# A fused decoder layer: projection bias as fp32 matmuls ahead of the tokens, a load in two parts, a new order of work

## What was changed

The bias becomes one row of fp32. For each unit a one-row fp32 product starts the accumulation, and the two token products follow it; the high and low parts of the bias and their two steps are gone. The load of part 1's weights and tile 1's tokens becomes two loads, one behind the other in the same queue. The lists of all engines are put in a new order, and the fillers ahead of the first load go from 35 to 21, with 6 more behind the first unit. The core of the diff:

```diff
 
         first = sb("first", [P, C * P + C * PART + NT * 2 * DH])
-        second = sb("second", [P, C * PART + C * P])
+        second = sb("second", [P, C * PART])
+        third = sb("third", [P, C * P])
         ctx_pack = sb("ctx_pack", [P, C * 2 * S2 + 2 * C * D + 6 + 1])
         early = sb("early", [P, 3 * D + 1 + NT * D])
         proj = sb("proj", [P, 3 * C * D])
         late = sb("late", [P, 4 * D + C * (D + E)])
-        xT = [by_chunk(first[:, 0:C * P], P), by_chunk(second[:, C * PART:], P)]
-        w_part = [by_chunk(first[:, C * P:C * (P + PART)], PART), by_chunk(second[:, 0:C * PART], PART)]
+        xT = [by_chunk(first[:, 0:C * P], P), by_chunk(third[:, :], P)]
+        w_part = [by_chunk(first[:, C * P:C * (P + PART)], PART), by_chunk(second[:, :], PART)]
         rope = by_chunk(first[:, C * (P + PART):], 2 * DH)
         ctxT = by_chunk(ctx_pack[:, 0:C * 2 * S2], 2 * S2)
         _c0 = C * 2 * S2
...
@@ -269,6 +267,7 @@
         def _(sp):
             sp.dma_start(first[:, :], first_d).then_inc(qkv_in[0], 16)
             sp.dma_start(second[:, :], second_d).then_inc(qkv_in[1], 16)
+            sp.dma_start(third[:, :], third_d).then_inc(qkv_in[2], 16)
             sp.dma_start(ctx_pack[:, :], ctx_d).then_inc(ctx_in, 16)
             sp.dma_start(early[:, :], early_d).then_inc(early_in, 16)
             sp.dma_start(proj[:, :], proj_d).then_inc(proj_in, 16)
...
                                base=0, pattern=[[0, R], [-1, P]], channel_multiplier=1).then_inc(masks_set, 1)
             turned(0, 0)
             turned(0, 1)
+            keep_v(0)
             turned(1, 0)
             turned(1, 1)
-            x_plus_bias()
+            keep_v(1)
             causal(0)
             causal(1)
+            x_plus_bias()
             causal(2)
             causal(3)
-            keep_v(0)
-            keep_v(1)
+            causal(4)
+            causal(5)
             xbo_low(0)
-            causal(4)
-            expert_low(0)
-            xbo_low(1)
-            causal(5)
+            down_low(0)
             causal(6)
             causal(7)
-            down_low(0)
             inverse_root("r1", 0)
+            expert_low(0)
             down_low(1)
             down_low(2)
+            xbo_low(1)
+            inverse_root("r1", 1)
+            expert_low(1)
+            down_low(3)
             plus_beta(x1_beta, x1, "x_beta", 0, x1_done, x1b_done)
-            down_low(3)
+            plus_beta(x1_beta, x1, "x_beta", 1, x1_done, x1b_done)
             down_low(4)
-            down_low(5)
-            expert_low(1)
-            down_low(6)
-            inverse_root("r1", 1)
-            plus_beta(x1_beta, x1, "x_beta", 1, x1_done, x1b_done)
-            down_low(7)
             inverse_root("delta", 0)
             inverse_root("r2", 0)
             plus_beta(x2_beta, x2, "f_beta", 0, x2_done, x2b_done)
             inverse_root("delta", 1)
             inverse_root("r2", 1)
+            plus_beta(x2_beta, x2, "f_beta", 1, x2_done, x2b_done)
             square_low_p(0, 0)
+            down_low(5)
+            down_low(6)
             square_low_p(0, 1)
             square_low_p(0, 2)
...
                         last._wait_ge(done, t + 1)
                 return last
 
+            def bias_rows(t, part):
+                if t == 0 and part == 0:
+                    pe.wait_ge(ones_k_set, 1)
+                bias = nc.tensor.matmul(qkv_banks[t][part][:, 0:PART], ones_k[:, :],
+                                        bias_w[:, part * PART:(part + 1) * PART], start=True, stop=False)
+                if t == 0 and part == 0:
+                    bias._wait_ge(bias_in, 16)
+
             def project_qkv(t, part):
-                out_ap = qkv_banks[t][part][:, 0:PART]
                 for c in range(C):
-                    tokens = nc.tensor.matmul(out_ap, xT[t][:, c, :], w_part[part][:, c, :], start=(c == 0),
-                                              stop=False)
-                    if t == 0 and c == 0:
+                    tokens = nc.tensor.matmul(qkv_banks[t][part][:, 0:PART], xT[t][:, c, :], w_part[part][:, c, :],
+                                              start=False, stop=(c == C - 1))
+                    if c == 0 and t == 0:
                         tokens._wait_ge(qkv_in[part], 16)
-                bias = nc.tensor.matmul(out_ap, ones_k[:, :], bias_r[:, part * PART:(part + 1) * PART],
-                                        start=False, stop=True)
-                if t == 0 and part == 0:
-                    bias._wait_ge(bias_lo_done, 1)
-                bias.then_inc(qkv_done, 1)
+                    if c == 0 and t == 1 and part == 0:
+                        tokens._wait_ge(qkv_in[2], 16)
+                tokens.then_inc(qkv_done, 1)
 
             def project_ctx():
 
@@ -702,43 +708,48 @@
                 if quarter == 3:
                     last.then_inc(down_done, 1)
 
-            keep_warm(35, warm_set)
+            keep_warm(21, warm_set)
+            bias_rows(0, 0)
             project_qkv(0, 0)
+            bias_rows(0, 1)
+            bias_rows(1, 0)
+            keep_warm(6)
             project_qkv(0, 1)
+            bias_rows(1, 1)
             project_qkv(1, 0)
             project_qkv(1, 1)
+            turn_q(0, 0)
             turn_k(0)
-            turn_q(0, 0)
-            turn_q(0, 1)
             project_ctx()
             scores_for_max(0)
+            turn_q(0, 1)
             scores_for_max(1)
             turn_q(1, 0)
             turn_k(1)
             scores_for_max(2)
             turn_q(1, 1)
+            scores_for_max(3)
             turn_q_max(0, 0)
-            scores_for_max(3)
             scores_for_max(4)
             scores_for_max(5)
             scores_for_max(6)
+            scores(0)
             turn_q_max(0, 1)
-            scores(0)
             scores_for_max(7)
+            scores(1)
             scores_for_max(8)
-            scores(1)
+            scores_for_max(9)
             scores(2)
             turn_q_max(1, 0)
-            scores_for_max(9)
+            scores_for_max(10)
             scores(3)
-            scores_for_max(10)
+            scores_for_max(11)
             scores(4)
-            scores_for_max(11)
             pe.wait_ge(vbd_done, 1)
             pe.wait_ge(kbd_done, 1)
             scores(5)
+            turn_q_max(1, 1)
             scores(6)
-            turn_q_max(1, 1)
             scores(7)
             sums(0, 0)
             values(0, 0)
...
             project_out(0, 1)
             sums(1, 1)
             values(1, 1)
+            turn_x1(0)
             sums(1, 0)
-            turn_x1(0)
-            values(1, 0)
             project_xq(0, 0)
             project_xq(0, 1)
+            values(1, 0)
             cross_scores(0, 0)
             cross_scores(0, 1)
             cross_scores(0, 2)
...
             ffn_up(0, 0)
             ffn_up(0, 1)
             turn_x2(1)
             expert(0)
+            ffn_up(1, 0)
+            ffn_up(1, 1)
             ffn_down_hi(0, 0)
             ffn_down_lo(0, 0)
             ffn_down_hi(0, 1)
             ffn_down_hi(0, 2)
             ffn_down_hi(0, 3)
+            ffn_down_hi(1, 0)
             ffn_down_lo(0, 1)
             ffn_down_lo(0, 2)
             ffn_down_lo(0, 3)
-            ffn_up(1, 0)
-            ffn_up(1, 1)
-            ffn_down_hi(1, 0)
+            expert(1)
             ffn_down_hi(1, 1)
-            expert(1)
             ffn_down_lo(1, 0)
             ffn_down_hi(1, 2)
             ffn_down_hi(1, 3)
...
                 copy(moe[:, t, :], bank_s2[t][:, 0:D + E])._wait_ge(moe_done, t + 1).then_inc(moe_kept, 1)
 
             act.dma_start(bias_w[:, :], b_qkv).then_inc(bias_in, 16)
-            bias_high()
-            prime()
             keep_qkv(0, 0)
+            split_k_hi(0)
+            split_hi(0, 0)
             keep_qkv(0, 1)
-            split_hi(0, 0)
-            split_k_hi(0)
             keep_qkv(1, 0)
-            split_hi(0, 1)
             keep_qkv(1, 1)
             keep_q(0, 0)
-            keep_q(0, 1)
             keep_k(0)
             split_k_hi(1)
+            split_hi(0, 1)
             split_hi(1, 0)
+            keep_ctx_keys()
+            keep_q(0, 1)
             split_hi(1, 1)
-            bo_high()
             keep_k(1)
             keep_q(1, 0)
-            xbo_high(0)
             keep_q(1, 1)
-            expert_high()
             keep_q_max(0, 0)
-            keep_ctx_keys()
+            exps(0)
             keep_q_max(0, 1)
-            exps(0)
             exps(1)
             exps(2)
             keep_q_max(1, 0)
-            xbo_high(1)
             exps(3)
             exps(4)
             exps(5)
+            keep_q_max(1, 1)
             exps(6)
-            keep_q_max(1, 1)
+            xbo_high(0)
+            expert_high()
             down_high(0)
-            down_high(1)
             exps(7)
             exps(8)
             exps(9)
+            down_high(1)
```

(109 more changed lines are left out.)

## The program it belongs to

```python
# per sequence: x is 256 x 256 fp32, ctx is 64 x 256; 16 heads of 16, 4 key heads
q, k, v = x @ Wq + bq, x @ Wk + bk, x @ Wv + bv          # 256 + 64 + 64 columns
q, k = rope(q), rope(k)
w = softmax(q @ k.T / 4 + causal_bias)
x = layernorm(x + (w @ v) @ Wo + bo)
# cross attention: 16 heads, clipped and masked scores, 64 keys
d = rs * (softmax(clip(scores(x @ xWq.T + xbq, ctx @ xWk.T + xbk))) @ (ctx @ xWv.T + xbv) @ xWo.T + xbo)
x = layernorm(x + layernorm(d) * gamma + beta)
# feed-forward: 256 -> 1024 -> 256, and an expert product weighted by the top two gate logits
y = square(relu(x @ up_w)) @ down_w + (x @ expert_weight) * top2(x @ gate_w).sum()
x = layernorm(x + layernorm(y) * f_gamma + f_beta)
```

## The kernel as it stood

| quantity | value |
|---|---|
| median of 3 runs | 72.72 us (72.48 to 73.64) |
| profiled execution: its own time | 72.57 us |
| span in the profile, slowest core | 70.9 us (cores 70.4 to 70.9) |
| TensorE matmul busy | 59.5 us, 84% |
| VectorE busy | 50.6 us, 71% |
| ScalarE busy | 32.5 us, 46% |
| GpSimd busy | 31.4 us, 44% |
| DMA rate in slices 3 to 5 (3.5 to 8.9 us) | 253, 224, 238 GB/s |

### One profiled run, no edit

One profiled execution on the slowest core, in us unless ns is written; L12 is line 12 of the kernel. 1 busy time (PEld: TensorE's weight loads), 2 busy tenths in 40 slices (PEclk: granted clock), 3 DMA queues, 4 the chain that ended last, 5 costly groups with the idle time before them and its releaser, 6 DMA issues.

```text
span 70.9 us, 1534 instructions; the slowest of 8 cores (70.4 to 70.9 us)
## 1 busy us (share of the span) xinstructions
PE 59.5 (84%) x545; PEld 46.8 (66%) x545; DVE 50.6 (71%) x138; ACT 32.5 (46%) x79; POOL 31.4 (44%) x60
## 2 busy tenths in 40 slices
PE   2993899999989999999799998798999989994000
PEld 2991669797647564664595597677979989993000
DVE  2658099996997709466739958995869968794850
ACT  0631166949999997804263223302289004740000
POOL 5903025600019697989935623160338953001530
PEclk9999999999999999999999999999999999999995
DMA  0599899999991000000000000000000000000012
GB/s 0 153 253 224 238 372 323 301 338 323 342 342 46 0 0 0 0 14 0 0 0 0 0 9 0 0 0 0 9 0 0 0 0 0 0 0 0 0 46 102
DMA packets 1491, 6.08 MB, mean 86 GB/s; under 512 B 171, under 2 KB 460, under 8 KB 1228
## 3 DMA queue, kind: packets, MB, share of 16 engines
q1 hardware_dynamic: 1440, 5.94, 26.7%
q10 hardware_dynamic: 44, 0.05, 0.3%
HBM read 5.73 MB, written 0.26 MB: 85 GB/s over the span
## 4 chain that ended last, share of the span: by engine, by line
PE 51%; DVE 13%; ACT 9%; DMA 8%; issue 7%; POOL 7%; POOLq 1%; SPq 1%
DMA second<-second_dram 8%; PE tile_b L536 4%; PE tile_a L536 4%; PE bank_s L527 4%; PE tile_b L570 4%; POOL h_lo L334 4%; DVE sx L1105 3%; ACT qT L816 3%; PE tile_a L687 3%; PE tile_b L674 3%; PE tile_a L674 3%; PE bank_s L430 2%; DVE bn L1064 2%; DVE xrec L1113 2%; PE tile_a L695 2%
## 5 line engine op out<-in xcount | busy, mean ns | idle before, releaser
L323 POOL TENSOR_SCALAR_AFFINE_SELECT probs<-probs 128x512 f32<-128x512 f32 x8 | 5.0, 634 | 8.7 <-ACT probs L874 8.7
L315 POOL TENSOR_TENSOR rstd_r<-mv_r,neghalf 128x1 f32<-128x1 f32 x6 | 3.4, 572 | 11.4 <-DVE mv_r L1071 11.4
L413 PE MATMUL bank_warm<-warm 128*128 128x128 bf16 x73 | 6.5, 254 | 1.4 <-DVE warm L1198 1.4
L413 PEld LDWEIGHTS bank_warm<-warm 128*128 128x128 bf16 x73 | 5.5, 117 | 2.0 <-DVE warm L1198 1.4
L334 POOL TENSOR_TENSOR wdn_lo<-wdn,wdn_hi 128x256 fp32r<-128x256 f32 x8 | 5.7, 728 | 1.9 <-ACT wdn_hi L816 1.9
L874 ACT ACTIVATE probs<-bank_s 128x512 f32<-128x512 f32 x10 | 5.6, 605 | 0.3 <-PE bank_s L527 0.3
L1109 DVE RECIPROCAL rec<-tile_b 128x128 f32<-128x128 f32 x4 | 3.5, 926 | 2.9 <-PE tile_b L536 2.9
L1058 DVE TENSOR_REDUCE q_stk<-tile_b 128x2 fp32r<-128x512 f32 (+1 forms) x6 | 4.1, 691 | 0.9 <-PE tile_b L508 0.9
L527 PE MATMUL bank_s<-qT,kz 128*128 128x512 f32 x10 | 4.4, 455 | 0.3 <-ACT probs L874 0.3
L304 POOL TENSOR_TENSOR rot_s<-qk,first 128x96 f32<-128x96 f32 (+1 forms) x4 | 1.7, 417 | 6.2 <-ACT qk L816 6.2
L1133 DVE TENSOR_TENSOR probs<-probs 128x256 f32<-128x256 f32 x8 | 4.0, 556 | 0.5 <-ACT probs L891 0.4
(11 more groups left out here) (189 smaller groups left out, 176.3 us busy)
## 6 DMA issues: line engine op xcount, KB each, us to landing
wup<-up_dram SPq DMA_DIRECT2D x1, 1024.0 KB, 16.2
wdn<-down_dram SPq DMA_DIRECT2D x1, 1024.0 KB, 18.2
late<-late_dram SPq DMA_DIRECT2D x1, 776.0 KB, 13.1
proj<-proj_dram SPq DMA_DIRECT2D x1, 768.0 KB, 11.5
ctx_pack<-ctx_dram SPq DMA_DIRECT2D x1, 643.5 KB, 8.0
early<-early_dram SPq DMA_DIRECT2D x1, 640.5 KB, 9.5
first<-first_dram SPq DMA_DIRECT2D x1, 352.0 KB, 3.6
second<-second_dram SPq DMA_DIRECT2D x1, 320.0 KB, 5.8
```

Source lines behind the costliest of these rows:

```text
L315: pool.tensor_tensor(rstd[name][:, t:t + 1], mv[name][:, t, 1:2], neghalf[:, :], ALU.pow)._wait_ge(mv_done[name], t + 1).then_inc(rstd_don ...
L323: pool.affine_select(out=tile, in_=tile, compare_op=ALU.is_ge, fill=0.0, base=0, pattern=[[0, R], [1, P]], channel_multiplier=-1)._wait_ge ...
L413: filler = nc.tensor.matmul(bank_warm[:, 0:P], warm[:, :], warm[:, :], start=True, stop=True)
```

## Timing with the edit

New time over old: 1.064, so slower.

The kernel after takes 77.23 us (median of 10 runs, 76.86 to 77.59) against 72.66 us before: a ratio of 1.064, 95% interval 1.061 to 1.067. The forecast was 70.3 us, 69.0 to 71.8. The change makes the kernel 4.6 us slower. In some executions, of the kernel before too (75.25 and 75.95 us), one or two cores are some microseconds longer than the others; the ratios leave those executions out.

A forecast was written before the change was run, and what follows sets the result against it. TensorE was taken to set the end almost from the start, rarely idle to 65 us. Gains of 1.6, 0.5 and 0.5 us sum to 2.6, less 0.2 for new waits: 70.3 us, range 69.0 to 71.8.

The forecast's parts named there:

- the projections end near 9.1 instead of 10.77 us: Four projections at the kernel's start: only two of the second tile stand behind the last landing; 1.6 us gained.
- 0.85 us a unit: Projections on TensorE: each costs 0.85 us, so the two behind the last landing take 2 x 0.85 us.
- The bias products were taken as free: Projections: all new fp32 bias matmuls run ahead of the wait for the tokens; old biases cost 0.28 us each.
- The load: Second load without 128 KB of tokens: weights about 0.5 us sooner; tokens land near 7.4 us as third load.
- The order of work: New order after the projections: 0.5 us gained in the attention part and 0.5 us in the feed-forward part.
- The attention part: Row maxima start 1.5 to 1.9 us sooner; expert weights' copy moves behind exponentials, context keys' ahead; 0.5 us for both.
- The feed-forward part: Second tile's up-projection fills TensorE's wait for GpSimd's low halves of h: 0.5 us.
- its rival: Feed-forward part: TensorE waits on GpSimd's weight splits, 0.73 us each; 1.6 us given back, 71.9 us; within 2% had 0.21.

## Looking back

### Why the prediction was wrong

**The main cause.** The new kernel has 21 filler matmuls ahead of the first load where there were 35, and TensorE then stays at 1.2 GHz until about 19.5 us instead of rising at 4.2 to 7.3 us. With that one number changed in the otherwise unchanged old kernel it took 78.9 us, a ratio of 1.080 (1.072 to 1.089); with 50 fillers in the otherwise unchanged new kernel it took 73.1 us instead of 77.2. Everything on TensorE ahead of 19 us ran at half rate: a unit's token products 1.39 to 1.58 us instead of 0.85 to 0.92, the context projections 3.52 us instead of 1.81. The loss of 4.7 us is complete at 18.5 us and nearly all of it reaches the end. With the number of fillers put back to 35 in the new kernel it was still there, 76.2 to 78.3 us: a second part of the change, the bias products, stands in the way.

**The step that failed** is "the projections end near 9.1 instead of 10.77 us". It took 0.85 us a unit for granted and spoke neither of the fillers nor of the clock. They ended at 13.83 us. The diff showed the fillers going from 35 to 21, and the trace of before showed what they did on its slowest core:

```profile
1.39 3.47 PE L413 MATMUL bank_warm<-warm 128*128 128x128 bf16 x35 [1.39 <-DVE warm L1198]
4.70 0.91 PE L430 MATMUL tile_a<-first 128*128 128x192 f32 x4
...
7.31 0.92 PE L430 MATMUL tile_b<-second,first 128*128 128x192 f32 x4 [1.42 <-DMA second<-second_dram]
```

The last fillers ran at a faster pace, 7 instead of 5 in a quarter of a microsecond, and the first projection behind them at the full rate. Even 35 were few: on core 4 of the same execution, where the clock rose at 7.07 us, the first projection took 1.59 us. That cost the kernel nothing, as core 4 still ended its projections at 10.53 us and core 2, which waited for the second load, at 10.77.

The Trainium skill, page "TensorE: Matmul & The Clock Gate", section "What's actually happening", says that the array's clock is halved by default and that activity releases it; the trace agrees as far as the fillers go, but the products behind them did not release it: with 21 fillers TensorE was busy without a gap from 1.39 us on and its clock rose at 19.3 to 19.7 us on seven cores. Its section "Wait — 56ns, not 53.3ns?" has 107 ns from one 128-column bf16 matmul to the next at 1.2 GHz and 56 ns at 2.4; here 50 fillers took 5.42 us, 108 ns each, on a core whose clock rose only at 6.59 us.

**The bias products were taken as free**, since they stand ahead of the wait for the tokens. They were not. First, that wait was gone: TensorE reached the tokens after they had landed, so the products stood on the path in full, 0.93 + 0.93 + 0.64 + 0.94 = 3.4 us at 1.2 GHz and 1.9 us at 2.4, against 1.1 us at 2.4 for the old ones. With 35 fillers, on cores that rose by 4.7 us, the projections ended at 10.18 us with the new products, 10.03 with the old bias and 8.12 with no bias. An estimate: the 5.37 us from the end of the 35 fillers (4.81) to 10.18, put behind 21 fillers (3.81), give 9.2 us, or some tenths more, as the first load landed at 4.6 us. So the 9.1 us needed the high clock without the fillers that bring it, and no run had both. Second, they work against the rise of the clock: with 35 fillers and the one-row products 11 of 32 cores were late and the kernel took 76.2 to 78.3 us; with 35 fillers and the old bias one of 32 was late and it took 72.1 us, and with 35 fillers and no bias products 71.3 to 72.2 us. At 21 fillers they make little odds: with the old bias put back the kernel took 78.4 us.

**The load was right in direction and undersized.** The weights were forecast half a microsecond sooner and the tokens near 7.4 us; they landed at about 5.0 and 6.4 us. In this kernel it brought nothing, as TensorE came to them 3 us or more later.

**The order of work** was counted with 0.5 us in the attention part and 0.5 us in the feed-forward part. With fillers and bias of before put back, so that only loads and order differ, the kernel took 72.1 us, 1.4% less than before (0.6 to 2.3%). The attention part gave 0.86 us, more than counted, but the projections, forecast 1.6 us sooner, ended 0.19 us later on the slowest core, so the attention sums started only 0.67 us earlier. The feed-forward part gave little: its last product ended at 63.85 us against 64.65, only 0.13 us more than that. What the forecast named as its rival is there: TensorE waited 0.68 us for a weight split on GpSimd, which now stands behind the first tile's four low halves of h.

**The range** could not hold the time, because its rival mechanisms were waits of the new order, worth 1.6 us. None was a lower clock in the first 19 us, worth nearly three times that. It also ended at 71.8 us, just short of the 71.9 us of its own rival.

What stays open: how the 4.6 us divide between the fillers and the bias products, as each by itself is enough to keep cores late; why a busy TensorE stays at 1.2 GHz through fp32 work, and what about the one-row products matters. No run changed their rows, their type or their place alone. Nor was the early clock tried with the full change and a number of fillers between 35 and 50.

### What to carry to other kernels

Fillers ahead of the first load are no spare time: they decide the clock of everything behind them, and a count must be judged on the slowest of eight cores over several executions, since 35 of them left 11 of 32 cores late when other products followed. Before an idle-looking filler is cut, look at how long the same matmul takes ahead of and behind the clock's rise, and not at the granted clock of the page ahead of its first change. When a transfer is made shorter, ask whether the engine behind it will be free at the new landing, at the clock that it will then have.

### What the hardware showed unexpectedly

- TensorE was busy without a gap from 1.39 to 18.5 us, 2.42 us of bf16 fillers first and mostly fp32 products after, and stayed at 1.2 GHz on seven of eight cores until 19.3 to 19.7 us. Being busy was not enough.
- Cores of one execution differ: 4.24 to 7.27 us for the first rise in the kernel before, 4.15 to 20.83 us with 35 fillers and the one-row bias. A core's span follows its rise: 69.2 us at 4.15, 74.6 at 16.43, 76.6 at 20.83.
- A one-row fp32 product of 192 columns is no cheaper on TensorE than one of 128 rows: at 1.2 GHz 0.64 to 0.94 us, against 1.39 to 1.58 us for two of 128 rows, 0.70 to 0.79 us each.
- The clock can fall with only short pauses ahead of it: with the bias products left out one core rose at 4.37 us, stood idle for 0.20 and 0.94 us, and was back at 1.2 GHz at 11.19 us. Core 7 of that execution rose at 5.31 us, stood idle for 0.20 and 0.77 us and did not fall, so what made the first one fall is not shown.
